# Attention's first q and k rows picked by matmuls instead of fetched back from DRAM; the other splits moved under the first maxima

## What was changed

In `project`, k of the two token groups of batch 0 and q of unit 0 come first. 0/1 matrices (from a constant table of 1344 columns, converted once by GpSimd) multiply their parts, which gives the 48 rows of each of four heads in PSUM; ScalarE and VectorE copy them to kst and qst. So unit 0 needs no rows from DRAM. GpSimd normalizes the second half of the tokens. The other five splits of q and k run in `attend`, on ScalarE and GpSimd, during the first maxima, where four `late` pieces of TensorE work (q of the last token group, v of batch 1) stand between the tiles. SyncE's queue takes six of the eight stores in `attend`. The `rows` step of unit 0 stands two tiles later. Unit 0's rows of ones are written again, since the copy goes over them. `full` and `rest` stay allocated, and the expert stages share one set of input semaphores. Removed stretches of over three lines are cut; they are in the functions above.

```diff
         p[:, None] + P * (NT + np.arange(BLOCKS))[None, :],
+        chosen_rows(np).reshape(P, -1),
     ]
     return np.ascontiguousarray(np.concatenate(rows, axis=1).astype(np.float32))
+SROWS = HALF + PROWS
+def chosen_rows(np):
+    sel = np.zeros((P, 2, 2, PARTS, SROWS))
+    for pair in range(2):
+        for r in range(2):
+            for m, product in enumerate(PRODUCTS):
+                for o in range(2):
+                    for d in range(DK):
+                        sel[(pair * 2 + r) * DK + d, o, pair, product[o], r * HALF + m * DK + d] = 1
+    return sel
+SEL_COLS = 4 * PARTS * SROWS
 CONST_COLS = 3 * P + EXPERTS + 2 * NT + EXPERTS * EXPERTS + 3 * BLOCKS + 1
...
                                          [PARTS, 2 * BATCH * KT, P])).then_inc(k_ones, 16)
+                    sp.dma_start(sel_f[:], consts[:, CONST_COLS:CONST_COLS + SEL_COLS]).then_inc(sel_in, 16)
                     sp.dma_start(w1_sb[:], w1.rearrange("e c n -> c e n")).then_inc(w1_in, 16)
...
                     pool.memset(vx[:], 1.0).then_inc(ones_ready, 1)
+                    pool.wait_ge(sel_in, 16)
+                    pool.tensor_copy(sel_bf[:].rearrange("p o a m c -> p (o a m c)"), sel_f[:])
                 @block.vector
...
             parts = sb("parts", [P, 2, 2, PARTS, QH], BF16)
+            full = sb("full", [P, 2, 2, QH])
+            rest = sb("rest", [P, 2, 2, QH])
+            SPLITS = [(1, 0), (1, 1), (0, 0), (0, 1), (1, 2), (1, 3), (0, 2), (0, 3)]
+            SPLIT_BANKS = [banks[n] for n in (3, 6, 2, 7, 2, 0, 1, 7)]
+            IN_PROJECT = 3
+            t_done, t_copied, qk_done, v_done, head_ready, rest_ready, mid_ready, v_ready = (
+                sem(f"b_{n}") for n in ("t", "tc", "qk", "v", "hd", "rs", "md", "vr"))
+            full_ready = sem("b_full")
             q_in = [sem(f"q_in{s}") for s in range(UNITS)]
...
             parts_out = [[sem(f"b_out{o}{s}") for s in range(2)] for o in range(2)]
...
+            def stored(sp, o, g):
+                sp.wait_ge(parts_out[o][g % 2], 16 * PARTS * (g // 2 + 1))
             def store(sp, n):
-                g, o = n // 2, n % 2
+                o, g = SPLITS[n]
                 sp.wait_ge(low_ready, n + 1)
...
                     m += times
+            def split_full(act, n):
+                o, g = SPLITS[n]
+                act.wait_ge(qk_done, n + 1)
+                if g >= 2:
+                    act.wait_ge(parts_out[o][g % 2], 16 * PARTS)
+                act.activation(full[:, o, g % 2, :], SPLIT_BANKS[n], ACT.Identity, bias=bcol[:, o:o + 1])
+                act.activation(parts[:, o, g % 2, 0, :], SPLIT_BANKS[n], ACT.Identity, bias=bcol[:, o:o + 1]
+                               ).then_inc(head_ready, 1)
+            def split_rest(eng, n):
+                o, g = SPLITS[n]
+                eng.wait_ge(head_ready, n + 1)
+                eng.tensor_tensor(rest[:, o, g % 2, :], full[:, o, g % 2, :], parts[:, o, g % 2, 0, :],
+                                  ALU.subtract).then_inc(rest_ready, 1)
+            def split_middle(act, n):
+                o, g = SPLITS[n]
+                act.wait_ge(rest_ready, n + 1)
+                act.activation(parts[:, o, g % 2, 1, :], rest[:, o, g % 2, :], ACT.Copy).then_inc(mid_ready, 1)
+            def split_low(eng, n):
+                o, g = SPLITS[n]
+                eng.wait_ge(mid_ready, n + 1)
+                eng.tensor_tensor(parts[:, o, g % 2, 2, :], rest[:, o, g % 2, :], parts[:, o, g % 2, 1, :],
+                                  ALU.subtract).then_inc(low_ready, 1)
+            def product(pe, n, lo=0, hi=QH):
+                o, g = SPLITS[n]
+                return pe.matmul(SPLIT_BANKS[n][:, lo:hi], bw_sb[:, o, :], hT_g[:, g % 2, lo:hi],
+                                 start=True, stop=True)
+            def values_of(pe, g, bank):
+                for k in range(4):
+                    last = pe.matmul(bank[:, k * P:(k + 1) * P], hT_g[:, g % 2, k * P:(k + 1) * P], bw_sb[:, 2, :],
+                                     start=True, stop=True)
+                last.then_inc(v_done, 1)
             def load_q(sp, i, s):
...
                                      .rearrange("m g d t -> m (g d) t")).then_inc(k_in[b], 16)
...
+            def project():
+                h_ready, later_h, sel_done, sel_by_act, sel_by_dve = (
+                    sem(f"b_{n}") for n in ("h", "lh", "sel", "sa", "sv"))
+                norm_known = sem("b_norm")
+                V_BANKS = banks[4], banks[5]
+                K00, K10, K01, K11, Q0, Q1 = ((1, 0, 0, banks[3]), (1, 1, 0, banks[6]), (1, 0, 1, banks[0]),
+                                              (1, 1, 1, banks[1]), (0, 0, 0, banks[3]), (0, 1, 0, banks[6]))
+                def place(o, pair, half, bank):
+                    to = kst[0:SROWS, 0, pair, half * QH:(half + 1) * QH] if o else qst[0:SROWS, 0, pair, :]
+                    return to, bank[0:SROWS, :]
                 with nc.Block() as block:
...
                         norm_stats(dve, link)
-                        for t in range(NT):
+                        dve.sem_inc(norm_known, 1)
+                        for t in range(NT // 2):
                             normed(dve, H[:, t, :], X[:, t, :], t).then_inc(h_ready, 1)
...
+                        def full_k(n):
+                            dve.wait_ge(qk_done, n + 1)
+                            dve.tensor_scalar(full[:, 1, n, :], SPLIT_BANKS[n], bcol[:, 1:2], None, ALU.add
+                                              ).then_inc(full_ready, 1)
+                        full_k(0)
+                        full_k(1)
+                        split_rest(dve, 0)
+                        split_rest(dve, 1)
+                        split_low(dve, 0)
+                        split_rest(dve, 2)
+                        split_low(dve, 1)
+                        for g in range(2):
+                            dve.wait_ge(v_done, g + 1)
+                            dve.tensor_tensor(vall[:, 0, g * 4:g * 4 + 4, :],
+                                              V_BANKS[g].rearrange("p (t c) -> p t c", t=4),
+                                              brow[:, 0:1, :].broadcast_to([P, 4, P]), ALU.add)
+                            if g == 0:
+                                split_low(dve, 2)
+                        dve.wait_ge(sel_done, 4)
+                        dve.tensor_copy(*place(*K11)).then_inc(sel_by_dve, 1)
+                        dve.wait_ge(sel_done, 5)
+                        dve.tensor_copy(*place(*Q0)).then_inc(sel_by_dve, 1)
+                    @block.gpsimd
+                    def _(pool):
+                        pool.wait_ge(norm_known, 1)
+                        for g in range(2, NG):
+                            tiles = slice(4 * g, 4 * g + 4)
+                            pool.tensor_tensor(H[:, tiles, :], X[:, tiles, :],
+                                               mean[:, tiles].unsqueeze(2).broadcast_to([P, 4, P]), ALU.subtract
+                                               ).then_inc(later_h, 1)
+                            pool.wait_ge(later_h, 2 * g - 3)
+                            pool.tensor_tensor(H[:, tiles, :], H[:, tiles, :],
+                                               rstd[:, tiles].unsqueeze(2).broadcast_to([P, 4, P]), ALU.mult
+                                               ).then_inc(later_h, 1)
                     @block.scalar
...
                             act.activation(hT_g[:, g % 2, :], banks[g % 2], ACT.Copy).then_inc(t_copied, 1)
...
+                        def head_k(n):
+                            act.wait_ge(full_ready, n + 1)
+                            act.activation(parts[:, 1, n, 0, :], full[:, 1, n, :], ACT.Copy).then_inc(head_ready, 1)
+                        def keep(n, which):
+                            act.wait_ge(sel_done, n)
+                            act.activation(*place(*which), ACT.Copy).then_inc(sel_by_act, 1)
                         turned(0)
...
+                        turned(1)
+                        head_k(0)
+                        head_k(1)
+                        split_middle(act, 0)
+                        split_full(act, 2)
+                        split_middle(act, 1)
+                        split_middle(act, 2)
+                        keep(1, K00)
+                        keep(2, K10)
+                        turned(2)
+                        turned(3)
+                        keep(3, K01)
+                        keep(6, Q1)
                     @block.tensor
...
                         def turn(g):
-                            pe.wait_ge(h_ready, 4 * g + 4)
+                            if g < 2:
+                                pe.wait_ge(h_ready, 4 * g + 4)
+                            else:
+                                pe.wait_ge(later_h, 2 * g - 2)
                             for k in range(4):
                                 last = pe.transpose(banks[g % 2][:, k * P:(k + 1) * P], H[:, 4 * g + k, :], ident)
```

(127 more changed lines are left out.)

18 lines of the change are left out of this document (2 added, 16 removed).

## What the kernel has to compute

```python
x = x + linear_attention(layernorm(x))       # L0_attn_a, 2 x 1024 tokens, width 128
x = x + ffn(layernorm(x))                    # 8 experts, the best one of each token
# the stage of the change: 16 heads of 8, of h = layernorm(x), y = h + output
q = (h @ Wq + bq).reshape(B, S, 16, 8).transpose(0, 2, 1, 3)      # k, v likewise
attn = softmax(einsum('bhqd,bhkd->bhqk', q, k) * scale)
context = einsum('bhqk,bhkd->bhqd', attn, v)
x = x + layernorm_affine(h + context @ Wo + bo)
x = x + ffn(layernorm(x))
```

## The kernel as it stood

| what | value |
|---|---|
| time, three runs | 641.01 us (639.42 to 644.57) |
| the profiled execution | 645.28 us, span 643.5 us |
| busy share: PE, DVE, ACT, POOL | 85%, 72%, 66%, 19% |
| window 170 to 175 us: PE busy, PEclk | 0.00 us, 0.75 |
| window 185 to 195 us: PE, DVE busy, PEclk | 5.46, 10.00 us, 0.50 |
| window 210 to 215 us: PE, DVE, ACT busy, PEclk | 4.91, 4.79, 3.47 us, 0.50 |
| window 215 to 220 us: PE, DVE, ACT busy, PEclk | 5.00, 4.12, 3.95 us, 0.82 |
| window 300 to 320 us: PE, DVE, ACT busy, PEclk | 19.57, 19.57, 18.77 us, 1.00 |
| one step of a split, 128x512: DVE, ACT | 0.68, 0.63 us |

### Profiler output for the unedited kernel

The page is one execution under the profiler, slowest core; times in us unless marked ns, Lnnn a source line. Parts: engine busy times, 40 slices in busy tenths (PEclk is TensorE's granted clock), DMA queues, the critical chain, the costliest instruction groups (busy, mean ns, idle before and its releaser), DMA issues. The chain is left out here.

```text
span 643.5 us, 13218 instructions
## 1 busy us (share of the span) xinstructions
PE 545.2 (85%) x4919; PEld 289.0 (45%) x4919; DVE 464.8 (72%) x840; ACT 426.3 (66%) x763; POOL 125.2 (19%) x184
## 2 busy tenths in 40 slices
PE   3993899966444999999999999999999987489994
PEld 2883599963200222222222222222222254279993
DVE  6786344437778999999999999999995037724441
ACT  2226455523501799999999999999999955456560
POOL 1000467630010000000000000000003203067652
PEclk9996799996855799999999999999999998589997
DMA  6907322212661000001010010100000000822222
GB/s 161 359 12 107 75 75 68 71 34 58 211 229 50 1 16 27 16 12 38 14 38 16 4 37 14 39 14 27 15 3 2 2 1 0 133 70 70 73 58 83
DMA packets 33474, 37.52 MB, mean 58 GB/s; under 512 B 4070, under 2 KB 27430, under 8 KB 33350
## 3 DMA queue, kind: packets, MB, share of 16 engines
q1 hardware_dynamic: 29734, 27.63, 16.0%
q0 software_dynamic: 3680, 9.07, 5.3%
HBM read 22.93 MB, written 14.57 MB: 58 GB/s over the span
## 5 line engine op out<-in xcount | busy, mean ns | idle before, releaser
L1264 DVE TENSOR_REDUCE halves<-psum 128x2 f32<-128x1024 f32 x256 | 295.0, 1215 | 12.6 <-PE psum L1333 10.9
L1295 ACT ACTIVATE probs<-psum 128x512 f32<-128x512 f32 x512 | 276.6, 596 | 26.2 <-PE psum L1320 19.2
L1365 PE MATMUL psum<-probs,vst 128*32 128x256 f32 x2048 | 164.3, 393 | 8.1 <-ACT ctxT L1305 6.7
L1333 PE MATMUL psum<-kst,qst 48*128 48x512 bf16 x512 | 106.8, 404 | 22.5 <-DVE halves L1264 11.3
L1320 PE MATMUL psum<-qst,kst 51*128 51x512 bf16 x512 | 106.8, 391 | 0.3 <-DMA qst<-shift_rows 0.2
L786 PE MATMUL psum<-f_xT,f_w_now 128*128 128x128 f32 x736 | 92.8, 281 | 1.5 <-DVE f_xT L688 0.8
L1365 PEld LDWEIGHTS psum<-probs,vst 128*32 128x32 f32 x2048 | 40.9, 108 | 110.6 <-ACT probs L1295 54.2
L786 PEld LDWEIGHTS psum<-f_xT,f_w_now 128*128 128x128 f32 x736 | 88.4, 197 | 2.7 <-DVE f_xT L688 1.6
L1320 PEld LDWEIGHTS psum<-qst,kst 51*128 51x128 bf16 x512 | 27.1, 93 | 101.4 <-ACT probs L1295 89.6
L728 ACT ACTIVATE f_w_now<-w_sb 128x1024 f32 x46 | 48.4, 1056 | 32.0 <-PE psum L786 17.9
L811 POOL DMA_INDIRECT f_xin<-rows,f_source x46 | 44.5, 968 | 113.8 <-DMA rows<-f_hrow 88.8
(11 more groups left out here) (187 smaller groups left out, 460.1 us busy)
## 6 DMA issues: line engine op xcount, KB each, us to landing
w_sb<-L_ffn_w SPq DMA_DIRECT2D x1, 4096.0 KB, 15.3
qst<-q_parts SPq DMA_DIRECT2D x64, 48.0 KB
kst<-k_parts SPq DMA_DIRECT2D x32, 96.0 KB
rows<-f_hrow SPq DMA_DIRECT2D x8, 258.0 KB, 6.8
rows<-X SPq DMA_DIRECT2D x8, 256.0 KB, 5.6
q_parts<-parts SPq DMA_DIRECT2D x4, 384.0 KB, 2.9
k_parts<-parts SPq DMA_DIRECT2D x4, 384.0 KB, 3.5
X<-L_attn_a_x SPq DMA_DIRECT2D x2, 512.0 KB, 4.7
```

The source lines that it names most:

```text
L1264: dve.tensor_reduce(halves[:, s % 2, half, qt, 2 * pair:2 * pair + 2], bank, AX_X, ALU.max, negate=True).then_inc(dve_drained, 1)
L1295: act.activation(probs[:, a % 4, j, :], bank, ACT.Exp, scale=SCALE).then_inc(act_drained, 1)
L1333: last = pe.matmul(bank[:, j, :], qst[at:at + PROWS, s, pair, qt * P:(qt + 1) * P], kst[at:at + PROWS, b, pair, half * 512:(half + 1) * 51 ...
L1365: last = pe.matmul(VALUE_BANK[32 * h:32 * (h + 1), cols], vst[:, b, a, h, :], probs[:, a % 4, h, cols], start=(a + j == 0), stop=(a + j == ...
```

## Forecast, written ahead of the run

The opening was taken as bound by unit 0's DRAM round trip, then VectorE's reductions; the steady state, TensorE and VectorE both 98% busy, stays unchanged. Sum: 641.0 - 3.6 (scores) - 0.5 (clock) = 637 us, range 632 to 641.5.

## Measured

The edit saved 0.65% of the run time.

Over 20 runs each, the changed kernel took 637.78 us (635.07 to 645.39) and the kernel before 643.49 us (638.69 to 647.36); the ratio is 0.9935, 95% interval 0.9909 to 0.9960. By the ratio that is 4.2 us less (0.0065 x 643.5; the interval gives 2.6 to 5.9), the medians themselves lie 5.7 us apart; forecast were 4.1. The profiled execution took 639.51 us, its span 637.7.

The account below looks back on a forecast made before the run.

Parts of the forecast that it names:

- The main cause, picked rows instead of a round trip: Before unit 0's first maximum: the change removes the DRAM round trip for which TensorE waits 11.09 us for kst.
- The first maximum 7.5 us sooner: Unit 0's first maximum was to start at about 173.3 us instead of 180.90, 7.5 us earlier.
- The forecast's chain: Up to the first maximum: products, turns and split steps of 0.63 to 0.68 us, last picked row at about 171.5.
- About 1 us of stalls by the late pieces: Between first maxima: late pieces fit mostly into TensorE's idle half of each tile, 1 us allowed, shift near 194 us.
- The queue delays the shift rows: In SyncE's queue, shift DMAs stand behind six stores and two loads, going out near 200 us; scores start near 206.
- The 6.1 us read in the kernel before: Before the first scores: time from issue of the shift rows' DMAs to first score, taken as the scores' wait.
- The forecast's 196 us: After the first shift: time at which the shift DMAs would go out if the shift alone held them.
- Scores 3.6 us sooner: First scores of the stage were to start near 206 us against 209.60 before, 3.6 us less.
- A clock that no longer falls in the opening: Across the opening, TensorE's clock no longer falling to 0.50 may give another half microsecond.
- The sum, 4.1 us: Whole kernel: 3.6 us from earlier scores and 0.5 from the clock, taken from 641.0, giving 637 us.

Follow-up runs that it names:

- four variants: Changed kernel with GpSimd's normalizing behind VectorE's, shift DMAs ahead of two q stores, unit 0 rows from DRAM, or both first edits; ratios 0.9919, 0.9970, 1.0064, 0.9857.
- The setup alone: Kernel before plus only the 0/1 table loaded and converted, unused, and the expert stages' shared input semaphores: 648.00 us, ratio 0.9988 (0.9941 to 1.0035).
- two kernels with the old order: The kernel before, 643.49 us over 20 runs, and that kernel with the unused 0/1 table and shared semaphores added, 648.00 us, ratio 0.9988.

## Afterwards

### Why the prediction was right, and where its steps were not

Times here count from the end of rstd, the last step of the norm that opens `project`, in one trace of each kernel; two traces of the changed kernel differ by up to 0.7 us in them.

- **The main cause, picked rows instead of a round trip, was named rightly.** TensorE's 11.09 us wait for the k rows from DRAM is gone, and the first maximum came 5.5 us sooner (22.4 instead of 27.9). With the rows of unit 0 fetched from DRAM again and all else of the change kept, TensorE waited 8.74 us for them, and the first maximum came at 27.0 us, the first score at 56.9 (before 56.6, changed 53.2) and the last context at 369.2 (before 368.8, changed 364.8). So the picks are worth 4.4 us of the stage, counted to the last context, and all else of the change together takes 0.4 us back. That rest holds a loss of its own, GpSimd's work beside VectorE's (next step), and what the new order of the splits is worth without that loss stays open. The whole kernel with the rows from DRAM took 648.65 us against 646.37 us for the kernel before, ratio 1.0064 (1.0026 to 1.0103), where the full change has 0.9935 (0.9909 to 0.9960). That is a wider gap (1.3%, about 8 us) than the stage accounts for; the remainder lies outside the stage, and its cause is open.
- **The first maximum 7.5 us sooner: missed, it was 5.5.** The forecast's chain had no term for what GpSimd's normalizing does to VectorE's beside it. VectorE's eight operations took 5.37 us where sixteen had taken 4.19 us, and TensorE's first turn (its transposes of normalized tokens) began 4.55 us after rstd instead of 1.2. With GpSimd made to wait for VectorE's eight, they took 2.15 us and first maximum, shift DMAs and first score all came 4.2 us sooner. So the forecast erred the other way in the remaining chain, which was shorter: the first maximum then stood at 18.3 us against the forecast's 20.3 (173.3 - 152.98). The Trainium skill's page "SBUF — State Buffer", section "Who interferes with whom", has VectorE and GpSimd share a pair of ports under an exclusive lock, which `tensor_scalar` can take in its faster modes. By that rule one of the two stands while the other runs; the trace agrees with it for VectorE, whose first four operations took 1.08 to 1.20 us, each beside one of GpSimd's of 1.04 us, and whose last four, with GpSimd done, took 0.33, though it doesn't show the lock itself.
- **About 1 us of stalls by the late pieces (the four pieces of TensorE work put between the first maxima): right in size.** First maximum to first shift took 21.1 us, 19.9 before, and VectorE stood 0.99 us for TensorE in between. No run leaves the pieces out.
- **The queue delays the shift rows: right in kind, mis-sized twice, in opposite directions.** Forecast was that their DMAs go out behind the last stores at 47.0 us after rstd (200 - 152.98) and that the score starts 6 us later. Measured were 49.2 us and 4.0 us. The DMAs were late since the first maximum was: with GpSimd made to wait for VectorE's eight operations they went out at 45.0. The 6.1 us read in the kernel before was not the transfer alone: there the score also stood behind seven opening tiles in TensorE's program order, and its row names no wait for the DMA. With the shift's DMAs ahead of the last two q stores, TensorE's wait for them fell from 2.90 to 0.33 us, and first maximum to first score from 30.7 to 28.4 us. (The forecast's 196 us for DMAs held by the shift alone should read about 197, 194.2 and the 2.67 us from shift to DMA of the kernel before; the sum does not use it.)
- **Scores 3.6 us sooner: measured 3.4, by errors that cancelled.** That the size fits is luck: the DMAs went out 2.2 us later than forecast and the score followed them 2 us sooner than forecast.
- **A clock that no longer falls in the opening: missed.** It fell again. The maxima's pairs of matmuls take 0.61 us at the granted 0.50 and 0.39 us where it is 1.00, and both lengths occur in the opening of the changed kernel. First score to last context took 312.2 us before and 311.7 after, and the half-speed stretch behind the first score was shorter (until about 209.4 instead of 216.8 us, 6.5 instead of 7.2). A second trace of the changed kernel took 311.8 us there too, but four variants of it took 312.3 to 312.7, so the forecast's half microsecond is not shown.
- **The sum, 4.1 us: measured 4.2 by the ratio (2.6 to 5.9), 5.7 between the medians, 3.9 for the stage in the traces.** The forecast of 637.0 us started from 641.0 us, the median of three executions; 20 gave 643.49 us, and from there the same sum gives 639.4. That the changed kernel's 637.78 us lies so near 637.0 is partly chance. The 5.8 us between the two spans are more than the stage gave, and there too other stages have a part, where TensorE's clock rises and falls at other times: the same changed kernel reached rstd at 149.75 us in one trace and 151.65 in another, and needed 6.7 and 2.8 us from the output block's second rstd to the last expert stage's first f_below. The setup alone, without the change, showed 7.1 us there, with the clock at 0.50. Whether the change alters the odds of a clock that stays low there is open: the long interval stood in one of the two kernels with the old order, in one of the two traces of the changed kernel, and in all four of its variants.

### What to carry to other kernels

When work moves to GpSimd beside VectorE, look at what VectorE does in that very stretch: here 4 operations of 1.04 us on GpSimd cost 3.2 us on VectorE's critical eight, and with GpSimd started behind them the first maximum came 4.2 us sooner. When a transfer's issue moves, read its price from issue to landing in a stretch where the consumer really waits for it, not from issue to the consumer's start; and ask what else now stands ahead of it in the queue. To value a change of one stage, count from a mark inside both traces: the ends of the spans carried 2 us here that belong to other stages. And when a variant leaves one part of a change out, look at what the parts that stay cost each other before calling them worthless: here a gain of the new order and the loss by GpSimd may hide each other.

### What the runs showed of the hardware that was not expected

- VectorE's 128x128 `tensor_scalar` from SBUF to SBUF took 1.08 to 1.20 us where one of GpSimd's `tensor_tensor` ran beside it and 0.33 alone, a mean of 739 ns for the eight against 341 ns (the recorded spans overlap), while GpSimd's four took 1.04 us each in both cases: all of the delay fell on VectorE. VectorE's 128x512 subtraction of two SBUF tensors took 1.32 us beside GpSimd, 0.68 alone.
- Two kinds of VectorE operations whose input lies in PSUM were not slowed. A 128x512 `tensor_scalar` took 0.75 us with GpSimd's normalizing beside it (the kernel with GpSimd made to wait) and without (the changed kernel); the maxima took a mean of 1215 ns in the changed kernel, with GpSimd's splits beside them, and 1212 ns in the kernel before. The lines, in this order:

```profile
L1007 DVE TENSOR_SCALAR full<-psum,bcol x2: 751/751/751, 156.5 to 157.4; 128x512 f32<-128x512 f32 x2
```

```profile
L1007 DVE TENSOR_SCALAR full<-psum,bcol x2: 749/750/752, 158.2 to 159.1; 128x512 f32<-128x512 f32 x2
```

```profile
L1377 DVE TENSOR_REDUCE halves<-psum 128x2 f32<-128x1024 f32 x23 | 26.5, 1215 | 3.7 <-PE psum L1458 3.6
```

```profile
L1264 DVE TENSOR_REDUCE halves<-psum 128x2 f32<-128x1024 f32 x22 | 25.1, 1212 | 6.3 <-PE psum L1333 6.3
```

- In the opening of the changed kernel TensorE's granted clock went down to 0.50 while it did a tile's two matmuls every 1.13 us (a pair took 0.39 us at 187.74 us and 0.60 at 190.00). In the output stage it fell around the end of a 2.6 us pause of TensorE (at most 0.2 us ahead of it, at most 2 us behind), and came back about 3.4 us later in two traces (the kernel before, the second trace of the changed kernel) and not for over 20 us in the six others, of nearly the same program.
